# A graph network's sorted-edge tiles: VectorE builds each chunk's one-hot in one operation, not in two halves

### What does this kernel compute?

```python
def _L1_gnn_ref(node_features, senders, receivers, relation_types, basis, coeff, self_weight, bias):
    rel_weights = jnp.einsum('rb,bio->rio', coeff, basis)
    src_features = node_features[senders]
    seg_ids = receivers * N_REL + relation_types
    agg = jax.ops.segment_sum(src_features, seg_ids, num_segments=num_nodes * N_REL)
    agg = agg.reshape(num_nodes, N_REL, node_features.shape[1])
    aggregated = jnp.einsum('nri,rio->no', agg, rel_weights)
    ...
h = jnp.maximum(_layernorm(x, axis=-1), 0.0)
x = x + _L0_gnn_ref(h, L0_gnn_weight, src, dst, edge_type_16)
h = jnp.maximum(_layernorm(x, axis=-1), 0.0)
x = x + _L1_gnn_ref(h, src, dst, edge_type_32, ...)
```

### What does the change do?

`send` built the one-hot of a chunk of m columns in two operations, of the first half (rounded up) and of the rest. Now one operation covers the chunk: the same comparison over the same elements, so 8 operations a turn in place of 16. Destination, inputs, buffers and semaphores are as they were.

```diff
@@ -1267,8 +1267,7 @@
                 def send(n, j):
 
                     c0, c1 = CHUNKS[j]
-                    half = (c1 - c0 + 1) // 2
-                    for t0, t1 in ((c0, c0 + half), (c0 + half, c1)):
+                    for t0, t1 in ((c0, c1),):
                         m = t1 - t0
                         piece = nc.vector.tensor_tensor(
                             sends[:, j % DEEP, t0 - c0:t1 - c0, :].rearrange("p t (k e) -> p t k e", e=8),
```

### Where does the old version spend its time?

The page is one execution under the profiler, slowest core; times in us unless marked ns, Lnnn a source line. Parts: engine busy times, 40 slices in busy tenths (PEclk is TensorE's granted clock), DMA queues, the critical chain, the costliest instruction groups (busy, mean ns, idle before and its releaser), DMA issues.

```text
span 3152.5 us, 110890 instructions
## 1 busy us (share of the span) xinstructions
PE 2749.9 (87%) x38795; PEld 2315.1 (73%) x38796; DVE 2027.1 (64%) x5792; ACT 838.2 (27%) x2138; POOL 2285.5 (72%) x2300
## 2 busy tenths in 40 slices
PE   3099989889988888888868999999999999999998
PEld 3077777777777777777757888888888888888887
DVE  8866665666666666665676666666666666666666
ACT  2022222222222222222232222222222222222222
POOL 5067777777777777777747777777777777777774
PEclk9998998998999999999979999999999999999999
DMA  4022222222222222222212222222222222222222
GB/s 126 9 62 59 60 59 59 60 59 59 60 59 59 59 59 64 61 59 56 58 62 53 58 58 58 59 59 59 59 58 58 59 59 59 59 58 58 59 59 59
DMA packets 94254, 187.17 MB, mean 59 GB/s; under 512 B 40720, under 2 KB 40726, under 8 KB 94080
## 3 DMA queue, kind: packets, MB, share of 16 engines
q0 software_dynamic: 71680, 113.68, 18.2%
q1 hardware_dynamic: 22555, 73.25, 6.9%
HBM read 179.65 MB, written 7.13 MB: 59 GB/s over the span
## 4 chain that ended last, share of the span: by engine, by line
PE 61%; DVE 10%; issue 10%; DVEq 9%; POOL 5%; DMA 4%; ACT 1%; ACTq 0%; SPq 0%; POOLq 0%
PE ps L908 22%; PE ps L924 17%; PE ps L888 8%; PE ps L876 5%; POOL gath L570 5%; PE ps L938 4%; DVEq L379 4%; DMA gath<-table,idx 3%; DVE swork L1273 3%; PE ps L898 2%; PE ps L929 1%; DVE swork L1137 1%; DVE swork L1138 1%; DVEq L361 1%; DVEq L1343 1%
## 5 line engine op out<-in xcount | busy, mean ns | idle before, releaser
L570 POOL DMA_INDIRECT gath<-table,idx x2240 | 2251.9, 1005 | 817.3 <-issue 655.8
L1273 DVE TENSOR_TENSOR swork<-swork,iotaT 128x768 bf16<-128x768 bf16 (+2 forms) x1804 | 819.1, 503 | 452.3 <-PE ps L908 228.4
L908 PE MATMUL ps<-h,swork 128*128 128x192 bf16 x9408 | 966.2, 254 | 1.5 <-DVE swork L1273 1.5
L908 PEld LDWEIGHTS ps<-h,swork 128*128 128x128 bf16 x9408 | 782.9, 100 | 97.0 <-issue 75.3
L924 PE MATMUL ps<-skeyhot,swork 128*64 128x288 bf16 x8064 | 659.2, 292 | 12.2 <-issue 12.2
L736 ACT ACTIVATE swork<-ps 128x192 bf16<-128x192 f32 x896 | 295.8, 330 | 1336.5 <-PE ps L908 1327.8
L876 PE MATMUL ps<-onehot,gath 128*64 128x112 bf16 (+1 forms) x10080 | 403.1, 216 | 161.8 <-DMA gath<-table,idx 112.4
L888 PE MATMUL ps<-W,aggs 65*70 65x65 f32 (+1 forms) x7168 | 512.5, 232 | 3.2
L876 PEld LDWEIGHTS ps<-onehot,gath 128*64 128x64 bf16 (+1 forms) x10080 | 359.8, 112 | 206.9 <-issue 181.4
L1286 DVE TENSOR_SCALAR skeyhot<-siotaK,skeys 128x576 bf16<-128x576 int16 (+1 forms) x902 | 421.3, 472 | 137.2 <-PE ps L924 131.5
L924 PEld LDWEIGHTS ps<-skeyhot,swork 128*64 128x64 bf16 x8064 | 390.9, 109 | 153.0 <-issue 123.1
(11 more groups left out here) (180 smaller groups left out, 917.4 us busy)
## 6 DMA issues: line engine op xcount, KB each, us to landing
swork<-sorted_src SPq DMA_DIRECT2D x114, 512.0 KB
gath<-table,idx POOLq DMA_INDIRECT x2240, 2.5
table<-h SPq DMA_DIRECT2D x10, 495.0 KB, 3.9
out_x<-h SPq DMA_DIRECT2D x5, 280.0 KB
xs<-in_x SPq DMA_DIRECT2D x1, 960.0 KB
onehot<-in_src SPq DMA_DIRECT2D x2, 275.0 KB
aggs<-in_dst SPq DMA_DIRECT2D x2, 275.0 KB
onehot<-in_edge_type SPq DMA_DIRECT2D x2, 275.0 KB
```

What stands on the lines that cost most here:

```text
L570: nc.gpsimd.indirect_dma_start(out=gath[:, b, c, 0:3 * DP], out_offset=None, in_=table[l], in_offset=bass.IndirectOffsetOnAxis(ap=idx[:, b ...
L908: last = nc.tensor.matmul(ps_pick[j % 2], sends[:, j % DEEP, t - c0, :], h3[:, t, :, 0:D], start=(t == c0), stop=(t == c1 - 1))
L1273: piece = nc.vector.tensor_tensor(sends[:, j % DEEP, t0 - c0:t1 - c0, :].rearrange("p t (k e) -> p t k e", e=8), offset[:, j * P:(j + 1) * ...
```

### How fast was the old version?

| | before |
|---|---|
| device time, median of 3 runs | 3165.22 us (3153.38 to 3169.33) |
| the profiled execution: its own time, span | 3154.24 us, 3152.5 us |
| TensorE (PE) busy | 2749.9 us, 87% of the span, 38795 matmuls |
| GpSimd (POOL) busy | 2285.5 us, 72%; of it L570 2251.9 us in 2240 gathers, mean 1005 ns |
| VectorE (DVE) busy | 2027.1 us, 64% |
| L1273, both halves of all chunks | 819.1 us in 1804 operations, mean 503 ns |
| ScalarE (ACT) busy | 838.2 us, 27% |
| TensorE's granted clock, mean | 0.968 |

### Faster or slower?

The edit cost 2.7% of the run time.

The change made the kernel slower: 3246.39 us (3233.26 to 3254.74) against 3159.3 us for the kernel before, measured with it, a ratio of 1.0272 with a 95% interval of 1.0241 to 1.0303. The profiled execution took 3252.61 us, its span 3250.7 us, 98.2 us more than the span before.

A forecast was written before the change was run, and what follows sets the result against it. Two streams bound the loops: GpSimd's back-to-back gathers and TensorE's wait for VectorE's y. Added gather delay of 45 us, less about 15 us for the shorter way to y, gave +30 us: 3192 us, range 3145 to 3245.

The forecast's parts named there:

- next to no slack: GpSimd's stream in the loops: twenty gathers with 0.30 us gaps need 25.0 us of a turn of about 26 us.
- a merged operation holds a gather longer: Gather held until VectorE's piece ends: a merged operation takes about 0.89 us, so a gather may lose 0.75 us, not 0.33.
- that term: Added gather delay on GpSimd: 0.4 to 0.8 us a turn, counted as 0.4 us x 112 = 45 us.
- one or two gathers caught a turn: Gathers starting behind a merged VectorE operation, together costing 0.4 to 0.8 us a turn on GpSimd's stream.
- Its row: Timeline row: the gather begun at 821.78, inside a run of L1273, took 1.28 us, 0.33 us more than its neighbour.
- the shorter way to y: Two sends stand before VectorE's y: merging saves 0.1 to 0.2 us a turn, at most 22 us; about 15 us deducted.
- TensorE's lead in the second layer: Takes up some of the gather delay, which first eats what the buffers hold; no separate size given.
- The saving on VectorE: Merging two pieces of a chunk in send saves only 0.06 to 0.1 us, since neighbouring pieces already overlap.
- the strongest way to the other side: Gathers fall between VectorE's operations, held no longer; only y path counts: 3147 us; faster by over 0.5% given 0.15.

### Why was the prediction right in direction and wrong in size?

The main cause of the measured outcome: GpSimd issues twenty gathers a turn back to back and has no time to spare in either loop, and a gather that starts during VectorE's one-hot comparison is held until a VectorE operation ends. With one operation for each chunk the holds grew from 0.96 to 2.13 us a turn in the first layer and from 1.37 to 2.12 us in the second. Over the launch the 2240 gathers sum to 104.2 us more, and the profiled span grew by 98.2 us.

- The prediction said that GpSimd has next to no slack and that a merged operation holds a gather longer. Both hold. In the second layer of the kernel before, TensorE and GpSimd ran level (from 1850 to 2950 us TensorE waited 47.0 us for y and 0.2 us for gathers); in the changed kernel GpSimd set the pace (4.1 and 65.3 us). With two of ten gathers left out, so that GpSimd had time to spare, the kernel with whole chunks took 3023.48 us and the one with halves 3107.46 us: there the same merge is 84 us faster. So the cost passes through GpSimd: VectorE's longer operations did not slow the kernel by themselves. By the Trainium skill, page "SBUF — State Buffer", section "Who interferes with whom", a VectorE instruction with two SBUF inputs contends with a GpSimd instruction that reads SBUF. The comparison has two SBUF inputs and each gather reads its indices from SBUF; of the gathers that met one of these operations in the changed kernel, with at least 0.17 us of it to run, 436 of 453 were lengthened, so the trace agrees.
- The step that failed is the size of that term. The prediction took one or two gathers caught a turn, for 0.4 us more each at most, which is 0.4 to 0.8 us a turn, and summed with the lower end, 45 us in all; the upper end would have given 90 us. Its row was one turn of the first layer in which one gather stood out. Over all turns the send operation lengthens about four gathers a turn, before and after, and the mean hold went from 0.18 to 0.40 us: about 0.95 us a turn for this line, and by layers 1.17 and 0.75 us with the other lines that shift with it.
- It deducted about 15 us for the shorter way to y. TensorE's wait for y did fall, from 77.3 to 14.8 us, but its wait for gathered rows rose from 112.4 to 244.1 us, so the deduction bought nothing: behind a pacemaker that got slower, TensorE only waited elsewhere. (The two terms as written, 45 less 15 us, lead to 3195 us and not to the 3192 us forecast, a difference that decides nothing.) It also let TensorE's lead in the second layer take up part of the delay. A lead is used up once, and the second layer's turns went from 26.35 to 27.10 us, by the growth of its holds.
- The saving on VectorE was put at 0.06 to 0.1 us a merge. Busy time fell by 60.3 us over some 900 merges, 0.067 us each: right, and off the path.
- What the prediction held to be the strongest way to the other side, that the gathers fall between the operations and are held no longer, did not occur: the number held a turn hardly changed, and each was held for longer.

The hold is not simply the length of the operation met. With four operations a chunk, 328 ns each, the kernel was also slower than with halves (ratio 1.0189), and single gathers were held over several short operations that followed each other without a gap: 157 were held past the end of the operation that they met, for 95 us in all, against 73 gathers and 21 us with halves. With only two of eight chunks merged the loss was the whole 2.65%, with the other six 1.26%. In each of these kernels the profiled span rose with the gathers' sum, within 10 us. What sets the sum is the length of the operations together with how many gathers meet them and where: with two merges the comparison lengthened 5.6 gathers a turn, for 0.28 us each, with all eight merged 4.1 a turn, for 0.40 us each. Why two merges bring more gathers into the operations' way stays open. Only swapping the two halves moved little, 12.3 us in the gathers' sum and nothing measurable in the time (ratio 1.0007), so halves are not a point of chance alone. A kernel with one input of the comparison outside SBUF, which might show the hold gone at full gather load, was not tried.

TensorE's granted clock fell too, from 0.968 to 0.945, but not as the cause: GpSimd's gaps stayed at 0.30 us, so it waited for no slower TensorE. In the kernel with two chunks merged one launch ran at a granted clock of 0.827 and took 3247.62 us, and the other three, at 0.942 to 0.945, took 3243.22 to 3246.60 us.

### What carries over to other kernels?

Where GpSimd issues indirect gathers back to back, take it as a candidate for the pacemaker even at 72% busy: add the gaps between its instructions, and see whether they are ever longer than the ordinary one. Then count what VectorE's operations add to its gathers over the whole trace, not in one turn, before changing their length; fewer and longer operations save VectorE's time and can cost more on GpSimd. If GpSimd has slack, the same merge pays.

### What did the runs show of the hardware?

- In the changed kernel a gather met by a comparison with two SBUF inputs took up to 0.79 us more in the second layer, and most were let go about 0.127 us ahead of the recorded end of a VectorE operation. All gathers that began over 45 ns into such an operation, with 0.17 us or more of it to run, were lengthened (313 in the kernel before, 389 in the changed one); the 69 and 17 that were met and not lengthened had begun earlier. By the Trainium skill, page "SBUF — State Buffer", section "Who interferes with whom", the ports that VectorE and GpSimd share are an exclusive lock, and for VectorE's 2-port modes it adds: "Whoever issues first gets the shared pair for the whole instruction". The release near an operation's end agrees. With each chunk in four operations a gather started at 588.39 us took 2.13 us and was passed over at the ends between short operations.
- Not every VectorE operation did this. Over the traces of all eight kernels, with gathers that began over 45 ns into the only VectorE operation under way and had 0.17 us or more of it to run, the comparison of the senders lengthened 2626 of 2626, the additions with one input in PSUM (TensorE's result memory; L1332 and L1263 of the kernel before) none of 47, and the second one-hot, a TENSOR_SCALAR (L1286), 591 of 621.
- With two of ten gathers left out and chunks in halves, TensorE waited 1.44 us a turn for y and its clock fell to the lower level in about every second turn; with whole chunks the wait was 1.08 us and it did not (granted clock 0.97 and 1.00 over 1850 to 2950 us). Over the launch this pair differed by 61.4 us of TensorE's busy time, beside 21.8 us of waiting for y. That the wait sets the clock was not tested by itself.
